# A second mixture of experts computed for the chosen experts only

**Profile.** How to read it: one execution, slowest core, us unless ns; L and a number is a source line. 1 busy time by engine, 2 the same in 40 slices (tenths; PEclk the granted TensorE clock), 3 DMA queues, 4 the chain that set the end, 5 groups by cost and what they waited for, 6 DMA issues and landing times.

```text
span 1493.8 us, 32483 instructions
## 1 busy us (share of the span) xinstructions
PE 1378.4 (92%) x13528; PEld 987.1 (66%) x13528; DVE 864.7 (58%) x1824; ACT 726.9 (49%) x1199; POOL 276.0 (18%) x260
## 2 busy tenths in 40 slices
PE   5997887999999999999999999998699659999998
PEld 3765664565666666666666666666466448888887
DVE  2444775656477777677776777766577642322232
ACT  2431222343376666676666666665356233433331
POOL 0002121000100001010001010000222145555552
PEclk9997997999999999999999999999899769999999
DMA  7783001000000000000000000000322011111200
GB/s 275 278 322 117 1 1 45 0 0 0 23 24 18 8 24 24 24 24 24 24 24 24 24 24 24 2 2 3 112 76 80 15 43 43 43 42 48 78 1 29
DMA packets 35885, 74.42 MB, mean 50 GB/s; under 512 B 5938, under 2 KB 27058, under 8 KB 33460
## 3 DMA queue, kind: packets, MB, share of 16 engines
q1 hardware_dynamic: 34500, 71.92, 14.2%
q10 hardware_dynamic: 1264, 0.72, 0.2%
HBM read 66.86 MB, written 5.77 MB: 49 GB/s over the span
## 4 chain that ended last, share of the span: by engine, by line
PE 67%; issue 22%; DVE 4%; ACT 3%; POOL 2%; DMA 1%; SPq 1%; POOLq 0%; DVEq 0%; ACTq 0%
PE psS L2061 12%; PE psA L1808 9%; PE psS L1795 8%; PE psC L1822 7%; PE psD L1756 6%; PE psD L1763 5%; PE psB L1808 4%; PE psB L1750 2%; PE psB L2073 2%; PE psA L2073 2%; PE psC L2073 2%; PE psD L2073 2%; PE psB L1516 1%; ACT arena L827 1%; PE psD L1516 1%
## 5 line engine op out<-in xcount | busy, mean ns | idle before, releaser
L1237 DVE TENSOR_SCALAR_CACHE_REDUCE arena<-psS 128x1604 f32<-128x1604 f32 x128 | 234.1, 1829 | 160.3 <-PE psS L1795 160.3
L820 ACT ACTIVATE arena<-arena,least 128x1604 f32<-128x1604 f32 x128 | 209.0, 1633 | 29.2 <-DVE arena L1237 29.2
L1808 PEld LDWEIGHTS psA<-ident,arena 128*128 128x128 f32 x1024 | 114.6, 141 | 98.2 <-issue 68.6
L1808 PE MATMUL psA<-ident,arena 128*128 128x128 f32 x1024 | 162.6, 281 | 6.6 <-ACT arena L827 5.8
L827 ACT ACTIVATE arena<-psA 128x512 f32<-128x512 f32 x128 | 76.5, 597 | 108.4 <-PE psA L1808 108.4
L1459 DVE TENSOR_TENSOR region<-region,psS 128x512 f32<-128x512 f32 x64 | 44.1, 688 | 146.4 <-POOL hid_low L646 95.4
L1795 PE MATMUL psS<-relbuf,region 32*128 32x400 f32 (+1 forms) x1024 | 122.2, 546 | 0.6 <-ACT relbuf L808 0.6
L1822 PE MATMUL psC<-arena 128*32 128x128 f32 (+1 forms) x3328 | 115.5, 275 | 1.0 <-DVE cT L1261 1.0
L2061 PE MATMUL psS<-x_high,w_high 128*128 128x512 f32 x256 | 100.9, 394 | 12.9 <-DVEq L1451 12.9
L1808 PE MATMUL psB<-ident,arena 128*128 128x128 f32 (+1 forms) x640 | 112.7, 274 | 0.0
L646 POOL TENSOR_TENSOR hid_low<-region,hid_high 128x512 fp32r<-128x512 f32 x64 | 82.3, 1286 | 138.6 <-ACT hid_high L953 137.8
(11 more groups left out here) (334 smaller groups left out, 2676.3 us busy)
## 6 DMA issues: line engine op xcount, KB each, us to landing
arena<-in_ctx SPq DMA_DIRECT2D x8, 1664.0 KB, 6.8
arena<-in_ctxT SPq DMA_DIRECT2D x8, 1601.0 KB, 10.2
region<-in_ctxT SPq DMA_DIRECT2D x16, 600.0 KB, 4.2
region<-in_L_ffn_w12T SPq DMA_DIRECT2D x16, 512.0 KB, 4.3
rel_scratch<-relbuf SPq DMA_DIRECT2D x18, 256.0 KB, 2.0
region<-in_L_ffn_w3T SPq DMA_DIRECT2D x8, 512.0 KB, 5.7
relbuf<-rel_scratch SPq DMA_DIRECT2D x64, 64.0 KB, 1.9
region<-in_ctxT SPq DMA_DIRECT2D x16, 200.5 KB, 2.5
```

Of the source, the lines that this page charges most:

```text
L820: act.activation(p4[p % 2], p4[p % 2], ACT.Exp, bias=least4[:, p % 2:p % 2 + 1], scale=-1.0, accum_out=total4[:, j, p:p + 1]).then_inc(sem ...
L1237: ts(p4[p % 2].rearrange("p (r k) -> p r k", r=QTR), psS[:, :].rearrange("p (r k) -> p r k", r=QTR)[:, :, 0:WQ], -1.0, None, ALU.mult, ALU ...
L1808: ins = pe.transpose((psA, psB)[g % 2][0:KEYS4[k], i_ * P:(i_ + 1) * P], p4[p % 2][:, k * P:k * P + KEYS4[k]], ident[:])
```

**Old kernel.**

| what | value |
|---|---|
| time, median of 3 | 1494.02 us |
| the profiled execution's own time | 1495.94 us |
| its span | 1493.8 us |
| granted TensorE clock, mean | 0.968 |
| TensorE busy | 1378.4 us (92%) |
| VectorE busy | 864.7 us (58%) |
| ScalarE busy | 726.9 us (49%) |
| GpSimd busy | 276.0 us (18%) |
| DMA moved | 74.42 MB |

**Computes.**

```python
scores = jnp.einsum('btd,ed->bte', x, gate_w)
topk_scores, topk_idx = jax.lax.top_k(scores, TOP_K)
topk_probs = jax.nn.softmax(topk_scores, axis=-1)
total_probs = jnp.sum(jax.nn.one_hot(topk_idx, E, dtype=topk_probs.dtype) * topk_probs[..., None], axis=-2)
h12 = jnp.einsum('btd,ehd->bteh', x, w12)
h1, h2 = (h12[..., :H], h12[..., H:])
hidden = jax.nn.silu(h1) * h2
expert_out = jnp.einsum('bteh,edh->bted', hidden, w3)
y = jnp.sum(total_probs[..., None] * expert_out, axis=-2)
```

**Patch.** The mixture computes each token for its two chosen experts alone. Ranks of the 8 logits give the choice; a prefix sum by matmuls with a triangle and with ones gives each choice a slot in its expert's area of a DRAM buffer, and 16 indirect DMAs (8 tiles x 2 choices) scatter the normed rows there, each with its number in a 257th column. A block is 128 slots of one expert. 2048 choices need at most 16 + 7 = 23 blocks, and 23 are always computed. The expert of a block is read from a table into a register, and the block's weights are addressed by it. Per block: one DMA reads 128 slots; then come two transposes, 4 float32 products of 512 columns, SiLU and multiplication, four transposes, 4 products of 256 columns, and an indirect DMA that scatters the 128 results to a second DRAM buffer. At the end both results of every token are read back and added with their weights. The slots are filled with blank rows once, at the start of the second cross-attention. All 8 experts' weights (12.6 MB) are loaded into SBUF during the second self-attention, one expert behind each tile's position tables, and that attention also takes the moments of the layer norm.

In the causal attention, the mask is added by a float32r product instead of a float32 one, the normed rows are turned two tiles ahead instead of one, the result's product goes to another PSUM area, and a tile's last transposes move into the next tile, behind its projections.

```diff
+TOPK = 2
+NB = TOPK * TILES + E1 - 1
+ROW = D + 1
+TOKENS = TILES * P
+SLOTS = E1 * TOKENS + (NB - TOPK * TILES) * P
+BLANK6 = 2 * P + TOPK * TILES + E1 + TILES + NB
+CONST6 = BLANK6 + ROW
+XG, XT6 = 4, 3
...
+            sp.wait_ge(sem("f3_done"), TILES + 1)
+            load("m6_const", const6, a["moe_const"])
+            sp.wait_ge(sem("m6_const"), 16)
+            load("m6_const", slots.rearrange("(b p) x -> p b x", p=P), bc(blank6, 1, SLOTS // P))
...
+                load("ld_w6", w6[:, t - 1], a["L1_ffn_w"][t - 1])
                 positions(t)
-
-
-            with sp.Fori(1, E1) as e:
-                sp.wait_ge(sem("f6_w"), e * EPARTS)
-                load_expert(e)
-            with sp.Fori(0, TILES) as t:
-                sp.wait_ge(sem("f6_sum"), t + (E1 * TILES + 1))
-                load("stored", out[bass.ds(t, 1)].rearrange("a p d -> (a p) d"), xt(t))
+            load("ld_w6", w6[:, TILES - 1], a["L1_ffn_w"][TILES - 1])
+
+            def load_block(i):
+                first = sp.value_load(ifirst6[0:1, i:i + 1], min_val=0, max_val=SLOTS - P)
+                load(f"m6_xg{i % XG}", xg6[i % XG], slots[bass.ds(first, P)])
+
+            sp.wait_ge(sem("m6_table"), 1)
+            sp.wait_ge(sem("m6_slotted"), TOPK * TILES * 16)
+            for i in range(NB):
+                if i >= XG:
+                    sp.wait_ge(sem("xnT_ps"), N6 + TILES + i - XG + 1)
+                    sp.wait_ge(sem("m6_ids"), i - XG + 1)
+                load_block(i)
+            for n in range(2):
+                sp.wait_ge(sem(f"m6_answered{n}"), len(range(n, NB, 2)) * 16)
+            for t in range(TILES):
+                load(f"m6_xg{t // 2}", back6[:, t].rearrange("p k d -> p (k d)"),
+                     answers[t * TOPK * P:(t + 1) * TOPK * P].rearrange("(p k) d -> p (k d)", k=TOPK))
+            for t in range(TILES):
+                sp.wait_ge(sem("m6_sum"), t + 1)
+                load("stored", out[t], xs[:, t, :])
...
+            pool.wait_ge(sem("m6_slot"), 1)
+            for t in range(TILES):
+                pool.wait_ge(sem("m6_copied"), t + 1)
+                for k in range(TOPK):
+                    n = k * TILES + t
+                    pool.indirect_dma_start(out=slots, out_offset=bass.IndirectOffsetOnAxis(ap=islot6[:, n:n + 1], axis=0),
+                                            in_=stage6[:, k, t], in_offset=None).then_inc(sem("m6_slotted"), 16)
+            for i in range(NB):
+                pool.wait_ge(sem("m6_ids"), i + 1)
+                pool.wait_ge(sem("m6_y"), i + 1)
+                pool.indirect_dma_start(out=answers, out_offset=bass.IndirectOffsetOnAxis(ap=iback6[:, i:i + 1], axis=0),
+                                        in_=y6[i % 2], in_offset=None).then_inc(sem(f"m6_answered{i % 2}"), 16)
...
+            def gated(i):
+                act.wait_ge(sem("m6_up"), i * 2 + 1)
+                if i >= 2:
+                    act.wait_ge(sem("m6_hid"), i - 1)
+                act.activation(act6[i % 2], psS[:, i % 2 * 1024:i % 2 * 1024 + I1], ACT.Silu).then_inc(sem("m6_act"), 1)
+
+            act.wait_ge(sem("m6_table"), 1)
+            gated(0)
+            for i in range(NB):
+                act.wait_ge(sem("m6_hT_ps"), i + 1)
+                if i >= 2:
+                    act.wait_ge(sem("m6_down"), i - 1)
+                act.activation(hT6[i % 2], psA[:, :], ACT.Copy).then_inc(sem("m6_hT"), 1)
+                if i + 1 < NB:
+                    gated(i + 1)
+                act.wait_ge(sem("m6_down"), i + 1)
+                if i >= 2:
+                    act.wait_ge(sem(f"m6_answered{i % 2}"), i // 2 * 16)
+                act.activation(y6[i % 2], (psB, psC)[i % 2][:, 0:D], ACT.Copy).then_inc(sem("m6_y"), 1)
...
+            ch(ts(pick6[:, 0], best6, 0.5, None, ALU.is_lt))
+            ts(best6, best6, 1.5, None, ALU.is_lt).then_inc(sem("m6_best"), 1)
+            dve.wait_ge(sem("m6_best"), 1)
+            ch(tt(pick6[:, 1], best6, pick6[:, 0], ALU.subtract))
+            dve.wait_ge(sem("m6_routed_ps"), TILES + 1)
+            ch(tt(place6, psC[:, 0:TILES * E1].rearrange("p (t e) -> p t e", e=E1), bc(base6, 1, TILES), ALU.add))
+            ch(tt(prod6, pick6, bc(place6, 1, TOPK), ALU.mult))
+            ch(dve.tensor_reduce(slot6, prod6, AX.X, ALU.add))
+            dve.tensor_copy(islot6[:].rearrange("p (k t) -> p k t", k=TOPK), slot6).then_inc(sem("m6_slot"), 1)
...
+            def turned(i):
+                dve.wait_ge(sem("xnT_ps"), N6 + TILES + i + 1)
+                if i >= XT6:
+                    dve.wait_ge(sem("m6_up"), (i - XT6) * 2 + 2)
+                dve.tensor_copy(xT6[i % XT6], psD[:, 0:D].rearrange("p (c q) -> p c q", c=KC)).then_inc(sem("xnT"), 1)
+                row = xg6[i % XG][:, D:ROW]
+                ch(ts(apart6[:, i:i + 1], row, float(TOPK * TOKENS), float(i * P), ALU.is_ge, ALU.mult))
+                tt(iback6[:, i:i + 1], row, apart6[:, i:i + 1], ALU.add).then_inc(sem("m6_ids"), 1)
+
+            def hidden(i):
+                dve.wait_ge(sem("m6_act"), i + 1)
+                dve.wait_ge(sem("m6_up"), i * 2 + 2)
+                if i >= 2:
+                    dve.wait_ge(sem("m6_hT_ps"), i - 1)
+                tt(hid6[i % 2], act6[i % 2], psS[:, i % 2 * 1024 + I1:i % 2 * 1024 + 1024], ALU.mult).then_inc(sem("m6_hid"), 1)
+
+            turned(0)
+            turned(1)
+            for i in range(NB):
+                hidden(i)
+                if i + 2 < NB:
+                    turned(i + 2)
+            for t in range(TILES):
+                dve.wait_ge(sem(f"m6_xg{t // 2}"), len(range(t // 2, NB, XG)) * 16 + 32)
+                for k in range(TOPK):
+                    ins = stt(out=xs[:, t, :], in0=back6[:, t, k], scalar=gate6[:, k, t:t + 1], in1=xs[:, t, :],
+                              op0=ALU.mult, op1=ALU.add)
+                    if k + 1 < TOPK:
+                        ch(ins)
+                ins.then_inc(sem("m6_sum"), 1)
...
-                    mm(psS[:, 512 * (c + 1):512 * (c + 2)], ident[:], bc(causal[:], 1, HH), start=True, stop=False,
+                    mm(psS[:, 512 * (c + 1):512 * (c + 2)], ident_r[:], bc(causal_r[:], 1, HH), start=True, stop=False,
...
-            def tile(t, before, more):
-                if more:
+            def tile(t):
+                if t + 1 < TILES:
+                    projected(t + 1)
+                if t:
+                    attn_turned_out("a2", t - 1, psD)
+                pe.wait_ge(sem("a2_s"), t + 1)
+                if t + 1 < TILES:
+                    mask(t + 1)
+                if t:
+                    attn_result("a2", t - 1, a2_wo)
+                attn_turned(work2, "a2", t, (psC, psD))
+                if t + 1 < TILES:
                     pe.wait_ge(sem("a2_vbd"), t + 1)
-                    turn_norm(t + (N2 + 1), psS)
-                if before is not None:
-                    attn_result("a2", before, a2_wo)
-                if more:
-                    projected(t + 1)
-                if before is not None:
-                    pe.wait_ge(sem("a2_done"), t)
-                if more:
-                    pe.wait_ge(sem("a2_s"), t + 1)
-                    mask(t + 1)
-                attn_turned(work2, "a2", t, (psC, psD))
-                if more:
                     values_of(psS[:, 0:512], a2_wv, t + 1).then_inc(sem("a2_v"), 1)
                 attn_weighted(work2, "a2", t, psC)
-                if more:
+                if t + 2 < TILES:
+                    turn_norm(t + (N2 + 2), psD[:, D:2 * D])
+                if t + 1 < TILES:
                     content(t + 1)
-                attn_turned_out("a2", t, psD)
...
-            crossed = ((0, 0), (0, 1), (1, 0))
-
-            def up(i, s, g, h):
-
-                if g == 0 and h == 0:
-                    pe.wait_ge(sem("f6_w"), i * (2 * EPARTS) + (s + 1) * EPARTS)
-                pe.wait_ge(sem("f6_hid"), hidden6(i, s, g, h) + 1)
-                w = [up6(part) for part in w6[s]]
-                for m in range(2):
-                    k = (h % 2) * 1024 + m * GT * P
-                    f = m * I1 + h * P
-                    todo = [(c, n) for c in range(KC) for n in crossed]
-                    for c, (wn, xn_) in todo:
-                        ins = mm(psS[:, k:k + GT * P], w[wn][:, c, f:f + P], x6[xn_][:, g * GT:(g + 1) * GT, c, :],
-                                 start=(c, (wn, xn_)) == todo[0], stop=(c, (wn, xn_)) == todo[-1])
-                ins.then_inc(sem("f6_h12"), 1)
-
-            def down(i, s, g):
-                n = group6(i, s, g)
-                pe.wait_ge(sem("f6_low"), n * HT1 + (HT1 + 2))
-                w = [down6(part) for part in w6[s]]
-                for k, ps in enumerate((psA, psB, psC, psD)):
-                    pe.wait_ge(sem("f6_sum"), n * GT + (k + 1 + TILES - GT))
-                    todo = [(c, m) for c in range(HT1) for m in crossed]
-                    for c, (hn, wn) in todo:
```

(188 more changed lines are left out.)

212 lines of the change are left out of this document (100 added, 112 removed).

**Effect.** The edit saved 7.0% of the run time.

The kernel after the change takes 1389.84 us (median of 4 runs, 1384.83 to 1393.38) against 1493.58 us for the kernel before on the same chip (1492.94 to 1495.92). The ratio is 0.9302, 95% interval 0.9279 to 0.9326. It is 103.7 us faster.

A forecast was written before the change was run, and what follows sets the result against it. TensorE was taken to bound the second mixture, whose terms sum to 216 us against 310, 94 less; 2 us given back in the second self-attention and 16 less in the causal attention lead to 1386 us, 1355 to 1425 in 8 of 10 cases.

The forecast's parts named there:

- The strongest rival: Second mixture: a block's gather, turns, activation and scatter run in series, 11 us a block, kernel near 1500 us; no separate chance given.
- Blocks, cold clock and register loads: Second mixture: 23 blocks of about 6.0 us take 138 us, the cold clock 5, register loads for the expert 5.
- Routing: Second mixture: routing reaches its slots some 23 us after x's last row, where the old stage needed 32 to its first product.
- Scatters: Before the blocks: 16 scatters one after another on GpSimd, estimated 1.4 us each, 23 us; gather and first turn take 5.
- Tail: End of the second mixture: last scatter, 2 MB read back, sums and store take 17 us, where the old tail took 3.
- give-back: Second self-attention: the weights' 12.6 MB arrive in gaps between its tables, at a cost of 2 us.
- shorten each of 8 tiles by 2 us: 16 less: Causal attention: mask falling from 1.88 to about 0.5 us, together with the reordering, shortens each of 8 tiles by 2 us.

**Why the prediction was right, and where its terms were off.**

The prediction was 1386 us with a range of 1355 to 1425; the time is 1389.84 us.

**The main cause.** The gain comes from the mixture: with the new mixture and the causal attention of before the kernel took 1395.5 us against 1493.7, which is 98.2 of the 103.7 us. It is fewer products on the engine that bounds the stage. Before, 64 pairs of tile and expert took 275 us, 4.3 us each, every product as three in float32r. Now 23 blocks take 5.82 us each in plain float32: each is dearer, but there are 0.36 times as many. No run changed the form of the products alone; at the old 4.3 us, 23 pairs would take 99 us, which is an estimate from these figures. That products set the 5.82 us is shown by a run that left out half of the first products: a block fell to 4.11 us and the kernel to 1352.1, and in both kernels the pieces of TensorE's work add up to the whole block. The prediction named this bound and computed 6.0 us a block.

**The strongest rival** was that gather, turns, activation and scatter of a block would run in series with its products, 11 us a block. It is refuted: TensorE was busy for 136.7 of the blocks' 137.5 us. With every result scattered twice the kernel took 1391.5 us, 1.7 more, where 29 would have shown if the scatter were in the block's round.

**Blocks, cold clock and register loads** were 138 + 5 + 5 = 148 us; measured are 137.5. The first products did run at half clock: 12 records of them took 8.2 us, which at the later pace (1.72 for four) would be 5.2. But the loads of the expert's number into a register left no gap between blocks, and a product of 512 columns took 0.86 us where 0.9 was taken, so that 23 blocks of 5.82 us make 134. The 5 us for the registers is the term that was wrong.

**Routing** was 23 us up to the slots and took 27.6. The prefix sums, which the prediction hadn't priced, took 7.0 us of TensorE (from 1196.2 to 1203.2), while VectorE waited for them. The granted clock was 0.50 in all of this stretch, but so it was before the change (1184.4 to 1216 us), so it is no reason for the miss. The other half of this step held: the comparison of 2.87 us beside a GpSimd subtraction fell to 0.69 when that subtraction was gone. By the Trainium skill ("SBUF — State Buffer", section "SBUF: two separate sides") VectorE and GpSimd share a port pair as an exclusive lock, held for a whole instruction; a VectorE operation with two SBUF inputs is held up by it when the GpSimd operation reads SBUF. The trace agrees: before, three such operations in a row took 2.87, 2.71 and 2.71 us beside three GpSimd subtractions of together 7.84 us, and the same kind took 0.69 us on either side of them. The rows of the kernel before (start, length, engine, line, operation):
```profile
1204.44 0.69 DVE L1437 TENSOR_TENSOR region<-region 128x512 f32<-128x512 f32 x1
1205.14 7.84 POOL L626 TENSOR_TENSOR w_low<-region,w_high 128x1024 fp32r<-128x1024 f32 x3 [1.24 <-ACT w_high L930]
1205.17 2.87 DVE L1438 TENSOR_TENSOR region<-region 128x512 f32<-128x512 f32 x1
...
1208.07 2.71 DVE L1439 TENSOR_TENSOR region<-region 128x512 f32<-128x512 f32 x1
...
1210.81 2.71 DVE L1440 TENSOR_TENSOR region<-region,tri 128x512 f32<-128x512 f32 x1
1213.56 0.69 DVE L1441 TENSOR_TENSOR region<-region 128x512 f32<-128x512 f32 x1
```

**Scatters.** 16 at 1.4 us, rounded to 23, plus 5 for gather and turn made 28; measured are 27.6. The 16 starts, 1.27 us apart, make 20.2 of them, and landing, gather and turn the other 7.4, so two errors of about 2.5 us cancelled here. Their place on the path is shown by scattering each row twice: 1411.3 us, 21.4 more, near the 20.2 that 16 more starts cost. The Trainium skill ("DMA: Bandwidth & Descriptors", section "Anatomy of one DMA — SWDGE (gpsimd) path") gives a DMA from GpSimd a fixed 2.0 us plus its bytes at 436 GB/s. For the 128 KB of a result that is an estimate of 2.3 us, and the trace has 2.4 us to landing. This is a latency: the scatters follow each other faster, one every 1.27 us.

**Tail.** 17 us were taken, 16.9 measured.

**Second self-attention.** 2 us were given back for the weights' transfers; it is 4.6 us longer in the trace after (144.9 against 140.3 us), and 3.7 to 8.5 us longer in five other traces that hold the same program. The step that was too small is this give-back. Part may be the moments now taken in its tiles (0.6 us of VectorE work per tile, not in the prediction's sum), part the transfers, part the clock. In one execution with the moments behind the attention it was 1.7 us longer than before, which points to them but doesn't settle it.

**Causal attention.** The step "shorten each of 8 tiles by 2 us: 16 less" was mis-sized: with the old attention put back the kernel took 1395.5 us, so the new one is worth 5.7 us by the medians. A tile did get shorter, and by more than was taken, from 15.11 to 12.56 us. What failed is that the gain of a tile was carried to the whole stage. From the first row maximum to the last, the tiles gained 14.7 us against the trace with the old attention put back and 16.9 against that of the kernel before. The new order's longer start and end gave back 8.1 and 5.2 us of it, so that the stage was 6.6 and 11.7 us shorter. These two traces hold the same old attention and differ in the clock: 1.00 and 0.50 was granted between 130 and 135 us. The mask had little part in it: with a float32 mask again, in the new order, a tile took 12.91 us, so mask records shorter by 1.2 us (0.71 against 1.88; about 0.5 was forecast) bought 0.35, and the order of the work 2.20.

**The sum.** The forecast is closer than its terms. The attention was taken 10 us too large (16 against 5.7), and the mixture with the give-back 6 us too small (92 against 98), and these errors cancelled in part. That 1386 came within 4 us of 1389.84 is luck to that extent.

**What to carry to other kernels.**

When a dense computation with a mask becomes a sparse one, first count the units that stay (here 23 of 64) and what one costs in its new form, in the trace's records of the same shape. Then add, as terms of their own, the steps that don't overlap: here 44.5 us of scatter, gather and tail, where the old tail was 2.8, stood against the 137.5 that the blocks saved. For a reordering, price the period of a tile and the start and end of the stage apart; here 5 to 8 of the 15 to 17 us that the shorter period gained between the first and the last tile were given back.

**What the runs showed of the hardware.**

- An indirect DMA that scatters 128 rows occupies GpSimd for 0.96 us, and the next starts 1.27 us after the start of the one before, alike for rows of 1028 and 1024 bytes; results are landed 2.4 us after issue.
- Matmuls whose operand address comes from a register that is loaded for each block ran without gaps: TensorE was busy for 136.7 of 137.5 us.
- The same attention program took 140.3 us in one execution and 135.2 in another; in the first the granted clock was 0.50 between 130 and 135 us, in the second 1.00. Differences of a few us between two single traces can be clock.
- The 9.3 MB of blank rows, 39.0 us to landing beside the cross-attention, cost it nothing that shows.
